# Query projection of a fused attention and expert layer: four weight buffers instead of two

## The diff under test

`wqA` gets two more buffers behind the first two, in memory that the residual input (`stream`) takes later, and two more semaphores. The loads for pairs 2 and 3 are issued at the start, behind those of `xq` and ahead of the first two of `xkb`; the load for pair `hp + 4` waits for the last matmul of pair `hp`.

```diff
     wqA = [A("wqA%d" % i, [128, 3072], BF16, offset=OFF_STR + 6144 * i).ap()
-           for i in range(2)]
+           for i in range(4)]
...
-            "WQ0", "WQ1", "XB0", "XB1",
+            "WQ0", "WQ1", "WQ2", "WQ3", "XB0", "XB1",
...
         def load_wq_usage(k, guard_t):
             hp = k % 8
-            qn = "WQ%d" % (k % 2)
+            qn = "WQ%d" % (k % 4 if k < 8 else k % 2)
             wts = [(sem["T"], guard_t)] if guard_t else []
             if k < 8:
-                dst = wqA[k % 2]
+                dst = wqA[k % 4]
...
         load_wq_usage(0, 0)
         load_wq_usage(1, 0)
         ld_small = load_xq_parts()
+        load_wq_usage(2, 0)
+        load_wq_usage(3, 0)
...
-                        wqA[hp % 2][:, 384 * c:384 * c + 128],
+                        wqA[hp % 4][:, 384 * c:384 * c + 128],
...
-            if hp + 2 < NHP:
-                load_wq_usage(hp + 2, guard[hp])
+            if hp + 4 < NHP:
+                load_wq_usage(hp + 4, guard[hp])
         load_wq_usage(8, guard[6])
         load_wq_usage(9, guard[7])
```

## The computation

```python
qkv = jnp.einsum('btc,fc->btf', x, w_qkv)          # q, k, v; 16 heads of 64
scores = jnp.einsum('bhqd,bhkd->bhqk', q, k) * hs ** (-0.5)
p = jax.nn.softplus(scores)
p = p * p * causal
attn = p / (jnp.sum(p, axis=-1, keepdims=True) + 1e-09)
out = jnp.einsum('bhqk,bhkd->bhqd', attn, v)       # heads merged again
x = _layernorm(x + out @ w_proj.T + b_proj)
# router, softmax, top 2 of 8 experts
out = ((combined + remap_bias) * weights).sum(axis=0)
x = _layernorm(x + out)
```

## The kernel as it stood

| | |
|---|---|
| time, median of 3 runs | 2023.59 us (2020.39 to 2044.11) |
| profiled execution, its own time | 2030.65 us |
| its span (slowest core, core 5) | 2028.7 us |
| spans of all cores | 1998.4 to 2028.7 us |
| TensorE busy | 1459.4 us (72%) |
| ScalarE busy | 1234.7 us (61%) |
| VectorE busy | 1155.9 us (57%) |
| matmuls of the queries, `psS<-xq,wqA`, x256 | 62.3 us counted busy in the first 160 us, 405 ns each |
| TensorE waiting there for `xq` / `wqA` / `wqK` / `xkb` | 41.5 / 12.8 / 1.9 / 12.8 us |

### Profiler output for the unedited kernel

The page is one execution under the profiler, slowest core; times in us unless marked ns, Lnnn a source line. Parts: engine busy times, 40 slices in busy tenths (PEclk is TensorE's granted clock), DMA queues, the critical chain, the costliest instruction groups (busy, mean ns, idle before and its releaser), DMA issues.

```text
span 2028.7 us, 26097 instructions; the slowest of 8 cores (1998.4 to 2028.7 us)
## 1 busy us (share of the span) xinstructions
PE 1459.4 (72%) x7968; PEld 637.9 (31%) x7968; DVE 1155.9 (57%) x1524; ACT 1234.7 (61%) x687; POOL 245.7 (12%) x362
## 2 busy tenths in 40 slices
PE   1767756777677776577877787988878436699991
PEld 0333323333333223242333332433323112344440
DVE  0015767676675766565655565656666647444447
ACT  0227768887887967989869688797899810000000
POOL 1110101111111001011020110201101001022110
PEclk9988888887988988798999999998999758699995
DMA  9778697876776015054272462833401024054542
GB/s 158 101 109 118 94 187 120 131 114 105 117 123 107 15 42 78 1 83 80 53 110 32 76 96 42 108 54 62 67 9 21 1 88 114 11 78 69 84 63 83
DMA packets 146384, 162.47 MB, mean 80 GB/s; under 512 B 8784, under 2 KB 135888, under 8 KB 146128
## 3 DMA queue, kind: packets, MB, share of 16 engines
q0 software_dynamic: 137328, 128.10, 44.3%
q1 hardware_dynamic: 8928, 32.71, 4.7%
HBM read 269.65 MB, written 16.97 MB: 141 GB/s over the span
## 4 chain that ended last, share of the span: by engine, by line
PE 30%; ACT 29%; DMA 16%; DVE 12%; issue 10%; POOL 1%; DVEq 1%; ACTq 0%; SPq 0%; POOLq 0%
ACT spb L1064 15%; ACT t_exp L1064 14%; PE psK L1064 12%; PE psV L1064 11%; DMA xkb<-xkf 6%; PE psS L1064 4%; DVE pbb L1064 3%; DMA scr<-rsb 3%; PE psA L1064 2%; DVE rsb L1064 2%; DMA bcb<-scr 2%; DMA xq<-xqf 2%; DVE stream L1064 2%; PE psB L1064 2%; DMA wqA<-wq 2%
## 5 line engine op out<-in xcount | busy, mean ns | idle before, releaser
L1064 ACT ACTIVATE t_exp<-psS 128x2048 bf16<-128x2048 f32 x320 | 600.7, 1877 | 206.5 <-PE psS L1064 183.7
L1064 ACT ACTIVATE spb<-t_exp 128x2048 bf16<-128x2048 bf16 x320 | 611.2, 1910 | 85.6 <-DVE pbb L1064 44.8
L1064 DVE TENSOR_TENSOR pbb<-spb 128x2048 bf16<-128x2048 bf16 x320 | 390.2, 1219 | 266.4 <-ACT spb L1064 243.7
L1064 PE MATMUL psS<-qall,kb 64*128 64x512 bf16 x1280 | 213.6, 412 | 206.8 <-ACT t_exp L1064 183.2
L1064 PE MATMUL psA<-pbb,vb 128*65 128x512 bf16 x640 | 271.9, 425 | 79.7 <-DVE vb L1064 38.1
L1064 PE MATMUL psB<-pbb,vb 128*65 128x512 bf16 x640 | 268.0, 419 | 0.0
L1064 ACT ACTIVATE lnr<-lnv 128x4 f32<-128x4 f32 (+1 forms) x6 | 1.2, 207 | 361.3 <-DVE lnv L1064 361.3
L1064 DVE TENSOR_TENSOR pbb<-pbb,mkb 128x2048 bf16<-128x2048 bf16 x128 | 156.8, 1225 | 13.4 <-DVE pbb L1064 0.2
L1064 DVE SCALAR_TENSOR_TENSOR stream<-psK,gates,stream 128x512 f32<-128x512 f32 x128 | 95.6, 747 | 120.9 <-PE psK L1064 120.2
L1064 PEld LDWEIGHTS psA<-pbb,vb 128*65 128x65 bf16 x640 | 74.5, 116 | 279.3 <-issue 250.8
L1064 DVE SCALAR_TENSOR_TENSOR stream<-psV,gates,stream 128x512 f32<-128x512 f32 x128 | 96.0, 750 | 106.0 <-PE psV L1064 105.5
(11 more groups left out here) (90 smaller groups left out, 1397.8 us busy)
## 6 DMA issues: line engine op xcount, KB each, us to landing
xkb<-xkf POOLq DMA_DIRECT2D x64, 1024.0 KB, 12.0
qall<-ew POOLq DMA_DIRECT2D x64, 256.0 KB, 7.0
ewh<-ew POOLq DMA_DIRECT2D x64, 256.0 KB, 6.9
wqK<-wq POOLq DMA_DIRECT2D x16, 512.0 KB, 7.0
stream<-xot SPq DMA_DIRECT2D x16, 512.0 KB, 11.1
wqA<-wq POOLq DMA_DIRECT2D x8, 768.0 KB, 10.3
out<-stream SPq DMA_DIRECT2D x12, 512.0 KB, 2.7
kvs<-vb SPq DMA_DIRECT2D x8, 520.0 KB, 9.6
```

The costliest lines, as they stand in the source:

```text
L1064: instr = getattr(eng, method)(*args, **kw)
```

## Forecast, written ahead of the run

The first 44.4 us were taken as bound by the `xq` transfers, then TensorE's weight waits as on the path to the keys. Waiting of 12.8 + 1.9 us falls to some 3 to 4: 2023.6 - 11 = 2012.6 us, range 2003 to 2023.

## Measured

About level: a run takes 0.33% less time than it did.

| | before | changed |
|---|---|---|
| time, median of 42 runs each | 2034.46 us (2020.39 to 2102.32) | 2025.0 us (2013.87 to 2099.27) |
| ratio, changed to before | | 0.9967, 95% interval 0.9952 to 0.9981 |
| span of the profiled core (core 5 in both) | 2028.7 us | 2021.7 us |
| TensorE busy on it | 1459.4 us | 1452.9 us |
| TensorE waiting for `wqA` / `wqK` on it | 12.8 / 1.9 us | 4.6 / 1.5 us |

The ratio leaves out the executions in which one die ran at a lower clock, and the two medians do not, which is why they lie further apart than it says. On a time of about 2030 us the ratio is 6.7 us less (3.9 to 9.7): a real gain, and about six tenths of the 11 us that were forecast.

A forecast was written before the change was run, and what follows sets the result against it.

The forecast's parts named there:

- the 11 us that were forecast: Start of the keys: about 11 us earlier through less waiting for query weights, shifting the whole end by as much.
- The three waits for the next weights are on the path: Queries, before the keys: TensorE pauses of 6.71, 2.72 and 3.35 us, together 12.8 us, all delay the first key matmul.
- Pairs 0 to 3 run without a stop, and the load of pair 4 lands at 76.3 us: Queries: pairs 0 to 3 run from 44.5 to about 74 us; pair 4's weights land at 65.05 + 2 x 5.6 us.
- 12.8 + 1.9 us of waiting today: Before the first key matmul, unchanged kernel: the waiting that the forecast set against some 3 to 4 us afterwards.
- Some 2 us of waiting come back: Queries, before pair 4: its weights land at 76.3 us, after pairs 0 to 3 end at about 74 us.
- priced at up to 7.8 us a pair: Queries: four pairs at 7.1 to 7.8 us each were to end the queries at about 106 us.
- 2023.6 - 11 = 2012.6 us: Whole kernel: time before less the earlier start of the keys; predicted 2012 us, range 2003 to 2023.
- the base: Whole kernel: the time before the change, taken as 2023.6 us, from which 11 us were subtracted.
- The chance of 0.98 for "within 2%": Whole kernel: chance that the time stays within 2%; faster or slower by over 2% got 0.01 each.
- The strongest way to the other side, a lower clock without pauses: Projections: TensorE without pauses draws a lower clock and loses the gain, about 2027 us; no chance of its own.

## Afterwards

### Why the prediction was wrong, and what of it held

**The main cause.** The change makes the kernel 6.7 us faster (ratio 0.9967, 0.9952 to 0.9981) because TensorE waits less for the query weights before it can begin the keys. Over all cores and two profiles each, the waits for `wqA` fell from 10.5 us to 6.1 us, the queries' matmuls took 1.2 us less (59.7 to 58.5), and the first key matmul starts 5.0 us earlier (113.7 to 108.7 us). Shifts of that start reach the end one for one, as closely as could be measured: with the last pair's query matmuls repeated it moved by 18.8 us and the cores' spans by 18.3 us; with no weights loaded for pairs 4 to 7 it came 13.8 us earlier and the spans were 12.9 us shorter.

**"The three waits for the next weights are on the path": right.** The forecast hung on the waits being ahead of the first key matmul and everything else behind it. The two kernels just named show it, and in three more, whose start moved by -8.4, -4.5 and +1.3 us, the cores' mean span moved by -9.2, -5.0 and +1.3 us. No later stage absorbed anything that could be measured (the standard errors are 1.1 to 1.6 us).

**Pairs 0 to 3 run without a stop, and the load of pair 4 lands at 76.3 us: right.** On the profiled core it landed at 76.50 us. That it was hit to 0.2 us is luck in part: over the cores of two profiles TensorE resumed at 76.1 to 80.9 us, in the mean at 78.2 us, so the load landed near 77.9 us. The keys of the profiled core started 10.0 us earlier against 11 forecast, but that core had been the latest of its eight before. That the load lands so late is caused by the two `xkb` loads of 1024 KB ahead of it in the queue, and this was shown: with them issued behind the weights of pair 6, the pause before pair 4 vanished on every core.

**"12.8 + 1.9 us of waiting today": wrong size; this is the step of the forecast gain that failed first.** They were read from the one core that the page shows, and that was the latest of eight to start its keys. The mean of sixteen core profiles is 10.5 us for `wqA` and 0.1 us for `wqK`; core 5 of that profile started its keys at 118.5 us, the mean core at 113.8 us, and in a second profile core 5 stood at 116.5 us. What makes one core wait 6 us and another 14 us is open. The change narrowed the spread too, from 109.7 to 118.5 us down to 106.3 to 110.0 us.

**"Some 2 us of waiting come back": too small.** It was 4.65 us on the profiled core and 6.1 us in the mean of both profiles. In the mean the landing was 1.6 us later than forecast, and the matmuls of pairs 0 to 3 were priced at up to 7.8 us a pair, which holds the slower stretch behind a pause; without that pause they ended at 72.2 us on the profiled core (72.1 us in the mean) and not near 74 us, so TensorE reached the gap sooner.

**The balance over the cores:** 10.5 + 0.1 us of waits before, less 6.1 + 0.4 us after (`wqA`, `wqK`), plus 1.2 us of faster matmuls, makes 5.3 us; the start moved by 5.0 us. The interval of the measured gain (6.7 us, 3.9 to 9.7) contains it. Against the forecast (14.7 us before, some 3.5 us after, 11 us of gain) the waits before were 4.1 us smaller, those after 3.0 us larger, and the 1.2 us of faster matmuls stood in no term.

**"2023.6 - 11 = 2012.6 us", range 2003 to 2023: wrong, and the term that failed most is the base.** The median is 2025.0 us, 12.4 us above the forecast. Of these, 10.9 us are the base: 2023.6 us came from three runs, while the median of 42 runs of the kernel before is 2034.46 us; the profiled execution of that kernel, 2030.65 us, was a hint that three runs lay low. The other 1.5 us are the gain, 9.5 us between the two medians and not 11; by the ratio it is 6.7 us, and 4.3 us are missing. With 6.7 us taken off, the base used would have given 2016.9 us, inside the range. A difference of 11 us taken off a base that uncertain needed a range that also held the base. The chance of 0.98 for "within 2%" was right.

**The strongest way to the other side, a lower clock without pauses, did not happen; the contrary did.** With no pause at all (no weights loaded for pairs 4 to 7) the granted clock stayed at 1.00 from 44 to 99 us, through the queries, on all eight cores, and the queries' matmuls took 56.2 us in the mean, 58.5 us in the changed kernel.

**Buffers or order?** Two buffers with the `xkb` loads spread between the weights gave 1.0012 (0.9975 to 1.0049) and 11.2 us of waits: with two buffers a load is issued one pair (about 7 us) before it is needed. That is too short even with no `xkb` in front: in the kernel before two such loads took 8.74 and 9.62 us, and TensorE waited 2.72 and 3.35 us for them. With the `xkb` loads spread, the two waits with 1024 KB in front were 6.34 and 1.29 us on the profiled core, and one of 3.18 us came with none in front. So it is not likely that order alone takes the waits away; only one order with two buffers was run, and a better one is not ruled out. Four buffers with the `xkb` loads ahead of pair 4 leave 6.1 us of waits, and with them issued behind the load of pair 6 they leave 3.1 us, now before pair 7, whose load then stood behind them.

### What to carry to other kernels

Before a wait read from the page goes into a sum, read it on every core: the page is of the slowest one, which need not be typical. Here it had 12.8 us of waits for the weights where the mean was 10.5 us, and in the changed kernel 4.65 us where the mean was 6.1 us, so it overstated the gain from both sides. A deeper prefetch pays only up to the next load that stands behind bulk transfers in the same queue, so list the queue in order with its KB and find the first load that lands late. For a gain of half a per cent, the doubt about the base (here 11 us between 3 and 42 runs) is as large as the gain and belongs in the range.

### What the runs showed of the hardware

- A pause can cost more than itself. After the 4.6 us pause of the changed kernel the granted clock was 0.50 for 3.7 us, in which 9 of the 128x512 matmuls ran, and 0.84 in the next 3.5 us; at 1.00, 39 ran in 8 us. With the pause taken away altogether the queries' matmuls took 56.2 us and not 58.5 us: 2.3 us for one pause. Not each one has this price: on the profiled core of the kernel before, the granted clock was 1.00 in the 3.6 us behind a pause of 2.72 us, and 0.65 in the 4 us behind one of 3.35 us. A granted clock of 0.50 is the level of 1.2 GHz, and 1.00 that of 2.4 GHz. The Trainium skill, page "TensorE: Matmul & The Clock Gate", section "What's actually happening", names these two levels. The trace agrees with it: 0.41 us for each matmul in the stretch at 0.50 and 0.205 us in that at 1.00, a factor of two. By that reading the 0.84 is a stretch that holds both levels.
- The same program's cores reached their first key matmul up to 8.8 us apart (109.7 to 118.5 us) in one execution, all of them with the same 256 matmuls of queries ahead of it.
- A load landed behind what was issued ahead of it in the same queue: 24.47 us after its issue with two loads of weights and 2048 KB of `xkb` in front, and with the `xkb` issued behind it TensorE no longer waited for it. As long as the queue had work its rate was steady: 2816 KB in 20.7 us before the change gave a forecast of 76.3 us for that landing, and 76.50 us was measured on that core. A load with nothing of size ahead of it did not keep that rate: 768 KB took 8.74 and 9.62 us, not 5.6 us.
